# Group sums of |2w|: half of the chunks added on VectorE, the sum handed to TensorE in three parts

## The diff under test

For every tile but 0, 1, 64 and 65, TensorE adds up the first eight chunks alone. VectorE adds the last eight in float32 (five operations) and leaves the sum in three bfloat16 parts: two are upper halves of float32 words, the third is the remainder. TensorE adds these with three matmuls. ScalarE makes |2w| of tile j+3 at the end of its step j, where it made that of tile j+2 after the step's first SiLU. The buffers of the float32 sums take the room of one of three output buffers.

```diff
 def pe_gsum(e, j):
...
+        n = 16 - NT if by_tree(j) else 16          # NT = 8
+        for c in range(n):
+            ii = e.matmul(bank(6, 0, 256), on4[:, :], mov[:, :, c, :], start=(c == 0),
+                          stop=(c == 15))
+        if by_tree(j):
+            e.wait_ge(S["tree"], tree_at[j])
+            for c in range(2):
+                e.matmul(bank(6, 0, 256), on4[:, :], upper(j, c), start=False, stop=False)
+            ii = e.matmul(bank(6, 0, 256), on4[:, :], glo[:, :], start=False, stop=True)
...
 # ScalarE
         for j in range(NGU):
             if j:
                 act_silu(e, 2 * j - 1)
-            act_abs(e, j + 2)
-            if j:
                 act_sq(e, 2 * j - 1)
+            if j == 0:
+                act_abs(e, 2)
             act_silu(e, 2 * j)
             act_sq(e, 2 * j)
+            act_abs(e, j + 3)
         act_silu(e, 2 * NGU - 1)
-        act_abs(e, NGU + 2)
...
 # VectorE
+    def dve_tree(e, j):
+        if not by_tree(j):
+            return
+        e.wait_ge(S["abs_done"], j + 1)
+        if tree_at[j] > 1:
+            e.wait_ge(S["g_mm"], trees[tree_at[j] - 2] + 1)
...
+        a4 = a2[j % 2][:, :].rearrange("p (u c m) -> p u c m", u=2, c=16)[:, :, 16 - NT:, :]
+        t = tree_of(j)
+        n = NT // 2
+        own(e, e.tensor_tensor(t, a4[:, :, 0:n, :], a4[:, :, n:, :], AL.add))
+        while n > 1:
+            n //= 2
+            own(e, e.tensor_tensor(t[:, :, 0:n, :], t[:, :, 0:n, :], t[:, :, n:2 * n, :], AL.add))
+        own(e, e.tensor_tensor(t[:, :, 1, :], t[:, :, 0, :], upper(j, 0), AL.subtract))
+        e.tensor_tensor(glo[:, :].rearrange("p (u m) -> p u m", u=2), t[:, :, 1, :], upper(j, 1),
+                        AL.subtract).then_inc(S["tree"], 1)
...
         for j in range(NPR):
             if 0 < j <= NGU:
                 dve_h(e, 2 * j - 1)
+            if j + 2 < NPR:
+                dve_tree(e, j + 2)
             if j + 1 < NPR:
                 dve_quant(e, j + 1)
             if j < NGU:
                 dve_h(e, 2 * j)
...
-    ost = [at("ost%d" % i, TQ, F32, XO + 4 * KB * (5 + i)) for i in range(3)]
+    ost = [at("ost%d" % i, TQ, F32, XO + 4 * KB * (5 + i)) for i in range(2)]
```

More of the change, by code:

```diff
@@ L28, with by_tree @@
 NPR = NGU + NDN
+NT = 8
+def by_tree(j):
+    return j >= 2 and j not in (NGU, NGU + 1)
 VFILL = (3, 3, 3, 3, 2, 2, 2, 3, 3, 3, 3, 2, 0, 0, 0, 0)
@@ L154, in build_nc @@
     a2 = [at("a20", 4096, BF16, o)]; o += 8 * KB
+    glo = at("glo", 256, BF16, o); o += 512
     o = max(o, C2 + 13 * KB + 512)
@@ L182, in build_nc @@
     ev = [at("ev%d" % i, TQ, F32, HO + 16 * KB + 4 * KB * i) for i in range(4)]
+    t1 = [at("t1a", 128 * NT, F32, HO + 124 * KB), at("t1b", 128 * NT, F32, XO + 28 * KB)]
     inv = at("inv", TQ, F32, XO)
@@ L194, in build_nc @@
              "xt_st0", "xt_st1", "pu_mm", "pu_ev", "s_mm", "mx_done", "ex_done", "p_done",
-             "pt_st0", "pt_st1", "pt_st2", "pt_st3", "pv_mm", "o_ev", "om_mm", "om_ev", "g_mm",
+             "pt_st0", "pt_st1", "pt_st2", "pt_st3", "pv_mm", "o_ev", "om_mm", "om_ev", "g_mm", "tree",
              "sc_done", "abs_done", "qt_done", "gu_mm", "silu_done", "h_done",
@@ L203, in build_nc, with tree_of, upper @@
     S = {n: nc.alloc_semaphore(n) for n in names}
+    trees = [j for j in range(NPR) if by_tree(j)]
+    tree_at = {j: n + 1 for n, j in enumerate(trees)}
+    def tree_of(j):
+        return t1[j > NGU][:, :].rearrange("p (u c m) -> p u c m", u=2, c=NT // 2)
+    def upper(j, c):
+        return t1[j > NGU][:, :].bitcast(BF16).rearrange("p (u c m x) -> p u c m x", u=2,
+                                                         c=NT // 2, x=2)[:, :, c, :, 1]
     def w_stat(j, u, c):
@@ L292, in pe_gsum @@
         mov = a2[j % 2][:, :].rearrange("p (u c m) -> p u c m", u=2, c=16)
-        for c in range(16):
-            ii = e.matmul(bank(6, 0, 256), on4[:, :], mov[:, :, c, :],
-                          start=(c == 0), stop=(c == 15))
+        n = 16 - NT if by_tree(j) else 16
[7 more added lines that the diff above has]
+            ii = e.matmul(bank(6, 0, 256), on4[:, :], glo[:, :], start=False, stop=True)
         ii.then_inc(S["g_mm"], 1)
@@ L570, in dve_norm @@
                 S["p_done"], 1)
+    def dve_tree(e, j):
[4 more added lines that the diff above has]
+            e.wait_ge(S["g_mm"], trees[tree_at[j] - 2] + 1)
+        else:
+            e.wait_ge(S["om_mm"], 32)
+        if j == NGU + 2:
+            e.wait_ge(S["gu_mm"], 2 * NGU)
+        a4 = a2[j % 2][:, :].rearrange("p (u c m) -> p u c m", u=2, c=16)[:, :, 16 - NT:, :]
[8 more added lines that the diff above has]
+                        AL.subtract).then_inc(S["tree"], 1)
     def dve_scale(e, j):
@@ L612, in dve_out @@
                 e.wait_ge(S["xr_ld%d" % (dd % 2)], 16 * (dd // 2 + 1))
-                if dd >= 3:
-                    e.wait_ge(S["out_st%d" % (dd % 3)], 16 * (dd // 3))
-            own(e, e.tensor_tensor(ost[dd % 3][:, hs], bank(2 * ((dd + 2) % 3) + half), inv[:, hs],
+                if dd >= 2:
+                    e.wait_ge(S["out_st%d" % (dd % 2)], 16 * (dd // 2))
+            own(e, e.tensor_tensor(ost[dd % 2][:, hs], bank(2 * ((dd + 2) % 3) + half), inv[:, hs],
                                    AL.mult))
-            own(e, e.tensor_tensor(ost[dd % 3][:, hs], ost[dd % 3][:, hs], act_[dd % 2][:, hs],
+            own(e, e.tensor_tensor(ost[dd % 2][:, hs], ost[dd % 2][:, hs], act_[dd % 2][:, hs],
                                    AL.add))
-            e.tensor_tensor(ost[dd % 3][:, hs], ost[dd % 3][:, hs], xr[dd % 2][:, hs],
+            e.tensor_tensor(ost[dd % 2][:, hs], ost[dd % 2][:, hs], xr[dd % 2][:, hs],
                             AL.add).then_inc(S["dn_ev"], 1)
@@ L766, in sp_prog @@
             e.wait_ge(S["dn_ev"], 2 * dd + 2)
-            e.dma_start(out=out_d[dd], in_=ost[dd % 3][:, :]).then_inc(S["out_st%d" % (dd % 3)], 16)
+            e.dma_start(out=out_d[dd], in_=ost[dd % 2][:, :]).then_inc(S["out_st%d" % (dd % 2)], 16)
             if dd + 2 < 16:
                 sp_res(e, dd + 2)
-        e.wait_ge(S["out_st0"], 16 * 6)
-        e.wait_ge(S["out_st1"], 16 * 5)
-        e.wait_ge(S["out_st2"], 16 * 5)
+        e.wait_ge(S["out_st0"], 16 * 8)
+        e.wait_ge(S["out_st1"], 16 * 8)
     with nc.Block() as block:
```

## What the kernel has to compute

```python
xn = layernorm(x)                                   # x: 4 x 2048 x 2048
def ternary_quant(w, g=64):                         # groups of 64 along a row
    w = w.astype(bfloat16); w_g = w.reshape(-1, g)
    scale = clip(mean(abs(w_g), -1, keepdims=True), 1e-8, None)
    return (clip(round(w_g / scale), -1, 1) * scale).reshape(w.shape)
gate, up = split(xn @ ternary_quant(w_gate_up).T, 2)   # w_gate_up: 16384 x 2048
h = silu(gate) * up
ffn = rms_norm(h) @ ternary_quant(w_proj).T            # w_proj: 2048 x 8192
out = x + causal_attention(xn) + ffn                   # 16 heads of 128
```

## Where the time went without the edit

| what | value |
|---|---|
| median of 2 runs | 2587.57 us (2536.49 to 2638.65) |
| profiled execution | 2536.25 us |
| its span, slowest core | 2534.4 us |
| PE, DVE, ACT busy | 92%, 48%, 33% of the span |
| granted TensorE clock in the gate/up and down stages | 1.00 |
| L458 ACT square of one half tile, mean | 625 ns |
| DVE busy from 1200 to 1600 us | 209.77 of 400 us |
| DVE busy from 2250 to 2500 us | 148.89 of 250 us |

### Its profile

One profiled execution on the slowest core, in us unless ns is written; L12 is line 12 of the kernel. 1 busy time (PEld: TensorE's weight loads), 2 busy tenths in 40 slices (PEclk: granted clock), 3 DMA queues, 4 the chain that ended last, 5 costly groups with the idle time before them and its releaser, 6 DMA issues.

```text
span 2534.4 us, 30789 instructions; the slowest of 8 cores (2522.8 to 2534.4 us)
## 1 busy us (share of the span) xinstructions
PE 2341.9 (92%) x11501; PEld 1144.1 (45%) x11712; DVE 1204.7 (48%) x1539; ACT 836.2 (33%) x1047; POOL 82.0 (3%) x158
## 2 busy tenths in 40 slices
PE   0999999989976499999999999999999999999998
PEld 0444444434433144555555544455555445555554
DVE  1620155545554311555555555555555565565554
ACT  0112255545544232333333333333333322222220
POOL 1000000000000000000000000000000000000000
PEclk9999999989997699999999999999999999999999
DMA  9936154655565751333333333333333354445551
GB/s 198 254 75 120 24 88 86 99 94 86 87 109 98 122 130 67 67 67 67 67 67 67 67 67 66 65 65 65 66 62 68 66 126 117 117 117 117 118 118 55
DMA packets 219553, 233.19 MB, mean 92 GB/s; under 512 B 189072, under 2 KB 189328, under 8 KB 204816
## 3 DMA queue, kind: packets, MB, share of 16 engines
q0 software_dynamic: 22176, 134.23, 30.0%
q1 hardware_dynamic: 197232, 96.98, 16.8%
HBM read 302.22 MB, written 16.78 MB: 126 GB/s over the span
## 4 chain that ended last, share of the span: by engine, by line
PE 87%; DMA 6%; issue 3%; DVE 3%; ACT 1%; SPq 1%; DVEq 0%; ACTq 0%
PE PS L355 35%; PE PS L376 17%; PE PS L226 8%; PE PS L294 7%; PE PS L241 6%; PE PS L305 4%; PE PS L233 4%; DMA PTB<-P 3%; PE PS L281 3%; PE PS L260 2%; DMA XT_own<-XN 1%; PE PS L300 1%; DVE sm L548 1%; DMA Xf<-x_p 1%; ACT P L419 1%
## 5 line engine op out<-in xcount | busy, mean ns | idle before, releaser
L355 PE MATMUL PS<-XT_own,w 128*128 128x512 bf16 x4031 | 891.1, 379 | 3.4
L355 PEld LDWEIGHTS PS<-XT_own,w 128*128 128x128 bf16 x4096 | 400.4, 98 | 483.4
L443 ACT ACTIVATE a<-w 128x4096 bf16<-128x4096 bf16 x96 | 346.6, 3611 | 329.8 <-DMA w<-wf_p 288.6
L376 PE MATMUL PS<-Hb,w 128*128 128x512 bf16 x2001 | 443.1, 380 | 4.3 <-DVE Hb L602 1.8
L548 DVE TENSOR_REDUCE sm<-PS 128x1 f32<-128x1024 f32 (+1 forms) x192 | 183.2, 955 | 353.1 <-PE PS L265 206.4
L602 DVE TENSOR_TENSOR Hb<-silu,PS 128x512 bf16<-128x512 bf16 x128 | 87.4, 683 | 528.3 <-ACT silu L451 528.3
L376 PEld LDWEIGHTS PS<-Hb,w 128*128 128x128 bf16 x2048 | 200.4, 98 | 238.1 <-issue 3.3
L451 ACT ACTIVATE silu<-PS 128x512 bf16<-128x512 f32 x128 | 76.4, 597 | 552.2 <-PE PS L355 552.2
L419 ACT ACTIVATE P<-PS,sm 128x1024 bf16<-128x1024 f32 (+1 forms) x192 | 171.5, 894 | 221.4 <-DVE sm L548 153.5
L590 DVE SCALAR_TENSOR_TENSOR w<-w,sc 128x1024 uint32<-128x1024 uint32 x192 | 225.8, 1217 | 0.0
L592 DVE TENSOR_TENSOR w<-w,a 128x4096 bf16<-128x4096 bf16 x96 | 220.0, 2292 | 10.7 <-DVE w L590 0.9
(11 more groups left out here) (66 smaller groups left out, 1319.7 us busy)
## 6 DMA issues: line engine op xcount, KB each, us to landing
w<-wf_p POOLq DMA_DIRECT2D x96, 1024.0 KB, 7.9
Xf<-x_p SPq DMA_DIRECT2D x16, 1024.0 KB, 6.3
Wq<-wq_p POOLq DMA_DIRECT2D x16, 512.0 KB, 8.6
Wk<-wk_p POOLq DMA_DIRECT2D x16, 512.0 KB, 6.9
Wo<-wo_p POOLq DMA_DIRECT2D x16, 512.0 KB, 14.3
accd<-ev SPq DMA_DIRECT2D x16, 512.0 KB, 2.7
act<-accd SPq DMA_DIRECT2D x16, 512.0 KB, 5.3
xr<-x_t SPq DMA_DIRECT2D x16, 512.0 KB, 6.2
```

Source lines behind the costliest of these rows:

```text
L355: ii = e.matmul(bank(bk + u), w_stat(j, u, c), XT[0][:, k:k + 512], start=(c == 0), stop=(c == 15))
L376: ii = e.matmul(bank(bk + half), w_stat(j, u, c), Hb[:, k * TQ + half * 512:k * TQ + half * 512 + 512], start=(k == 0), stop=(k == 63))
L443: e.activation(a2[j % 2][:, :], w[j % 4][:, :], AF.Abs, scale=2.0).then_inc(S["abs_done"], 1)
```

## A guess before measuring

TensorE sets the time where the change acts, but in gate/up a 16.5 us ring would make it wait. +31 us (gate/up) and -17 us (down) give +14 on 2536: 2550 us predicted, range 2508 to 2582.

## Measured

The edit cost 0.56% of the run time.

The changed kernel takes 2557.82 us (median of 39 runs), and its ratio to the kernel before is 1.0056 (95% interval 1.0034 to 1.0078): slower by half a per cent. The times lie in two groups, near 2535 and 2559 us for the kernel before and near 2557 and 2579 us for the changed one, and the ratio averages them in unequal shares; group against group the change costs 22 us, and what it does is therefore read from the stages of single cores.

What follows compares the result with a forecast made beforehand.

Steps and rivals of the forecast that it cites:

- Two terms of the sum: Gate/up stage +31 us and down stage -17 us, together +14 us on the whole kernel.
- The saving on TensorE: Three group-sum matmuls instead of eight save 0.57 us a tile, 53 us over 92 tiles at most.
- The cost of the tree: VectorE's five added operations per tile take 3.2 us, or 3.4 to 3.6 us with waits between dependent steps.
- The ring: Gate/up: SiLU, product, tree, quantization, product, square and |2w| sum to 16.5 us a tile, against TensorE's 15.4.
- The new place of |2w|: Gate/up, ScalarE: |2w| (3.61 us) now follows the quantization and must finish before the next SiLU.
- That TensorE would wait for the tree sum: In the gate/up stage TensorE waits about one microsecond per tile for VectorE's sum.
- The gate/up term: Gate/up stage: 62 tiles lose 0.5 us each, +31 us.
- The down term: Down stage: no SiLU or square, so 30 tiles keep the 0.57 us saving each, -17 us.
- The base: Whole kernel: 2536 us, the time to which the sum of +14 us was added.
- The way to the other side: Gate/up: first add at twice the rate and overlapping handoffs make the ring 15.8 us; -13 - 17, about 2506 us.

## Looking back

### Why the prediction was right about the mechanism and wrong in two terms and its base

**The main cause.** The change freed TensorE in the gate/up stage and gave the time back to a longer ring across ScalarE and VectorE: |2w|, SiLU, product, sum tree, quantization, product, square, and |2w| again take 16.55 us a tile, where TensorE needs 15.44 and the kernel before took 15.99. The stage grew by 35.0 us (1022.8 to 1057.8), the down stage, where the ring has no SiLU, product or square and is shorter than TensorE's work, shrank by 13.6, and +21.4 us is the result on core 0, within 0.3 us of it on the others. It is shown by opening the ring: with the square of the first half moved behind the next SiLU, and every operation kept, the stage took 990.5 us and the kernel 2495.49 us, ratio 0.9822.

**What failed.** Two terms of the sum were mis-sized, both too favourably: +31 us for the gate/up stage measured +35.0, and -17 us for the down stage measured -13.6. And the total of 2550 us, worked out on a base of 2536 us, stood beside a time of 2587.57 us for the kernel before, so that it reads as a gain where the sum says a loss. The three are taken up below, behind the steps that were right.

**The saving on TensorE (0.57 us a tile): right.** The opened ring ran at 15.44 us a tile against 15.99, a saving of 0.55; TensorE waited for nothing there, and the gate/up and the down stage of that kernel were 32.3 + 12.4 = 44.7 us shorter than in the kernel before, against 53 at most.

**The cost of the tree (3.4 to 3.6 us): right.** It took 3.52 us: 1.22, 0.69, and three of 0.42 to 0.43, with about 0.3 us of handoffs between them. The prediction had worked it out from 693 ns for 512 float32 results and 419 ns for 256.

**The ring (16.5 us, against 15.4 for TensorE): right,** 16.55 measured. That the ring and not VectorE's load sets the pace shows in the windows: from 1200 to 1600 us VectorE was busy 275.90 of 400 us in the changed kernel and 297.19 in the one with the open ring, which is faster. The Trainium skill, "Perfetto Trace Analysis", section "Identifying the Most-Contended Engine", says to optimize the engine with the highest occupancy first, and to judge TensorE by its share of peak and its weight loads rather than by its matmul share. No share in the page of the changed kernel names this ring: VectorE 58%, TensorE's weight loads 43%, its matmuls 91%, ScalarE 33%. The stage became 67.3 us shorter when the square was moved and no engine's work was made less.

**The new place of |2w|: right, and it matters more than it looks.** The prediction said that |2w| now follows the quantization and stands in the ring. With |2w| put back to its old place the tree waited 2.89 us for it, and a tile still took 16.01 us instead of 16.55. With the old order too, then, the tree's 3.5 us use up the whole saving of the gate/up stage (1026.0 us against 1022.8 before), and the kernel takes 2529.63 us, ratio 0.9959, on the down stage's gain alone. Of the 35.0 us, 31.8 come with the new place of |2w| and 3.2 are there without it. The new place without the tree was not run; the ring would be 16.55 - 3.52 = 13.0 us, an estimate, less than TensorE's 15.99, so it should cost nothing by itself.

**That TensorE would wait for the tree sum: right, but only as the place where it shows.** It waited 58.4 us in 62 places of the gate/up stage for the last tree operation. With the group sums moved later on TensorE that wait vanished, 57.8 us of waiting for the quantized tile came instead, and the stage took 1057.4 us.

**The sizes of the two terms: wrong.** The gate/up term was given as +31 us (62 tiles of 0.5) and measured +35.0, that is 0.56 a tile, because the ring was 16.55 and not 16.5. The down term was given as -17 (30 tiles of 0.57) and measured -13.6. A tile in mid-stage went from 15.56 to 15.02 us, 0.54 less, which over 30 tiles would be 16.2. The other 2.6 us went at the head of the stage, where the second group sum waits behind the reciprocal and now behind the tree as well. From the stage's first matmul to the first after that wait it took 30.27 us, before 29.72, although ten matmuls fewer lie in between. The clock was lower there as well, which the prediction had not in its sum: TensorE stood still for 3.3 us and then 1.77 us more, and over the tile behind that the granted clock was 0.92 on average (before 0.98), a mixture of the levels of 2.4 and 1.2 GHz; its first 63 matmuls took 15.22 us, before 14.25. These two terms are why 14 us were forecast and 21.4 came. In mid-stage the step itself held: tree, quantization and |2w|, which the prediction put at about 14 us, took 14.41 us where |2w| waits only for the quantization (2096.12 to 2110.53 us, core 0), and TensorE waited for nothing.

**The base: wrong.** The total of 2550 us was +14 on the profiled 2536 us. Read against the time given for the kernel before, 2587.57 us (the middle of 2536.49 and 2638.65), it says 1.5% faster, which is not what its own sum says and not what happened: the ratio was 1.0056, slower. The prediction gave a total in place of a ratio without saying which of the two times it stood against. That the measured ratio is just what +14 on 2536 makes is chance, because the terms were off by 7.4 us.

**The way to the other side: wrong.** A first add at twice the rate, because its inputs are bfloat16, would, with overlapping handoffs, have put the ring at 15.8 us. The add took 1.22 us for 1,024 results, as the float32 rows gave. The sum of that way was off as well: 62 tiles of 0.19 us are 12 us and not 13, and its 2506 us lie outside the stated range, which began at 2508. The Trainium skill, "VectorE: DVE Perf Modes", section "What auto-detection actually checks", says that the double rate of such an operation needs every tensor to be 16-bit. The trace agrees: 1.22 us for 1,024 float32 results of bfloat16 inputs, 2.29 us for 4,096 where all three tensors are bfloat16.

### What to carry to other kernels

Before work is moved from the busiest engine to an idle one, follow the in-order programs of the idle engines round one period and add up the ring that they close: a share of 58% busy says little if each operation waits for the one before it on another engine. If the ring is the longer, moving the wait on the bottleneck engine gains nothing; take a step out of the ring by its place in the order, as here the square and the product ahead of it, worth 1.1 us a tile without any work removed.

### What the hardware showed that was not expected

The matmuls whose moving operand is the upper half of float32 words, bfloat16 numbers four bytes apart, ran almost as fast as those with adjacent numbers: in the chain two took 0.23 us, and eight with adjacent ones 0.87, 0.115 and 0.109 us each.
